# Deviations and Wx of a residual block from stacked operands, product by 1/sd on GpSimd

### What is the reference?

```python
x = x + conv_block(group_norm(x))        # two 3x3 convolutions, 64 channels, 32 images of 56x56
t = to_tokens(x)                         # (32, 3136, 64)
t = t + attn(layer_norm(t))
# feed-forward on layer_norm(t) = (t - mean) / sd over the 64 channels of a token
Wx = einsum('bti,hi->bth', layer_norm(t), W)
Wx = (Wx - mean(Wx)) * rsqrt(var(Wx) + eps) * gamma + beta
for each token: y = sigmoid(Wx[token] + y @ V.T)
t = t + ys
```

### What does the change do?

t's parts are laid on the partitions once more: a 128-row operand holds the high part of one row parity on one half and the low part of the same parity on the other, so one matmul against a weight matrix that has the centering and the W columns side by side gives D on one half of a bank and U on the other. Two matmuls (the weights' high and low part) for each of two banks replace the two of D and the three of U. The operand is filled by four DMAs from SBUF to SBUF in every turn, 64 partitions x 392 words each. ScalarE reads D and U from halves of the two banks (two squares, two copies) and rounds the square by one more copy from SBUF; the product U / sd goes from VectorE to GpSimd. The second convolution has one bank in place of two. D and U lie two turns behind the chunk, the variance three, the product four. Before the first turn VectorE builds the four weight matrices of this stage and the matrix of averages with 14 small instructions, where it took four.

```diff
@@ PSUM banks and lags @@
-        ps1, ps2, psD, psV, psU, psG = ps[0:2], ps[2:4], ps[4], ps[5], ps[6], ps[7]
+        ps1, ps2, psE, psO, psV, psW, psG = ps[0:2], ps[2], ps[3], ps[4], ps[5], ps[6], ps[7]
-        U_LAG, V_LAG, T_LAG, WX_LAG = 2, 2, 1, 3
-        DRAIN = 4
+        T_LAG, D_LAG, V_LAG, WX_LAG = 1, 2, 3, 4
+        ST_LAG = 3
+        DRAIN = 5
@@ sync: new pair_up, called behind each store of t @@
+            def pair_up(it, k):
+
+                g, n = it * SLOTS + k, k % 2
+                sp.wait_ge(t_h, g + 1)
+                need(sp, d_done, g)
+                sp.dma_start(f32(pair_hl[halves[0], 0, :]), f32(t_hi[halves[0], n, :])).then_inc(paired, 16)
+                sp.dma_start(f32(pair_hl[halves[1], 1, :]), f32(t_hi[halves[1], n, :])).then_inc(paired, 16)
+                sp.wait_ge(t_l, g + 1)
+                sp.dma_start(f32(pair_hl[halves[1], 0, :]), f32(t_lo[halves[0], n, :])).then_inc(paired, 16)
+                sp.dma_start(f32(pair_hl[halves[0], 1, :]), f32(t_lo[halves[1], n, :])).then_inc(paired, 16)
...
-                    if fetch and k < SLOTS and k % CPI == CPI - 1:
+                    if fetch and k < SLOTS and k % CPI == 1:
@@ tensor: turn @@
                     if began(it, k, V_LAG) and k - V_LAG < SLOTS:
-                        pe.wait_ge(sq_l, g - 1)
-                        need(pe, sd_done, g - 2)
-                        pe.matmul(psV[:, 0:CN], average, sq_lo[:, k % 2, :], start=True, stop=False)
-                        pe.matmul(psV[:, 0:CN], average, sq_hi[:, k % 2, :], start=False, stop=True).then_inc(v_done, 1)
+                        n = (k - V_LAG) % 2
+                        pe.wait_ge(sq_l, g - V_LAG + 1)
+                        need(pe, sd_done, g - V_LAG)
+                        pe.matmul(psV[:, 0:CN], average, sq_lo[:, n, :], start=True, stop=False)
+                        pe.matmul(psV[:, 0:CN], average, sq_hi[:, n, :], start=False, stop=True).then_inc(v_done, 1)
+                    if began(it, k, D_LAG) and k - D_LAG < SLOTS:
+                        pe.wait_ge(paired, 64 * (g - D_LAG + 1))
+                        need(pe, sq_f_done, g - D_LAG)
+                        need(pe, u_done, g - D_LAG)
+                        pe.matmul(psE[:, 0:CN], lo_even, pair_hl[:, 0, :], start=True, stop=False)
+                        pe.matmul(psE[:, 0:CN], w_even, pair_hl[:, 0, :], start=False, stop=True)
+                        pe.matmul(psO[:, 0:CN], lo_odd, pair_hl[:, 1, :], start=True, stop=False)
+                        pe.matmul(psO[:, 0:CN], w_odd, pair_hl[:, 1, :], start=False, stop=True).then_inc(d_done, 1)
                     if k < SLOTS:
                         pe.wait_ge(h_l, g + 1)
-                        need(pe, s_done, g - 1)
-                        conv(ps2[k % 2], h_hi, h_lo, 1, c * CP, CP, 0).then_inc(c2_done, 1)
-                    if began(it, k, T_LAG) and k - T_LAG < SLOTS:
-                        pe.wait_ge(t_l, g)
-                        need(pe, sq_h, g - 1)
-                        n = (k - T_LAG) % 2
-                        pe.matmul(psD[:, 0:CN], center, t_lo[:, n, :], start=True, stop=False)
-                        pe.matmul(psD[:, 0:CN], center, t_hi[:, n, :], start=False, stop=True).then_inc(d_done, 1)
-                    if began(it, k, U_LAG) and k - U_LAG < SLOTS:
-                        need(pe, wx_done, g - U_LAG)
-                        n = k % 2
-                        pe.matmul(psU[:, 0:CN], wc_lo, t_hi[:, n, :], start=True, stop=False)
-                        pe.matmul(psU[:, 0:CN], wc_hi, t_lo[:, n, :], start=False, stop=False)
-                        pe.matmul(psU[:, 0:CN], wc_hi, t_hi[:, n, :], start=False, stop=True).then_inc(u_done, 1)
+                        need(pe, s_done, g)
+                        conv(ps2, h_hi, h_lo, 1, c * CP, CP, 0).then_inc(c2_done, 1)
@@ scalar: turn, the two squares at its head go; behind conv1's evacuation @@
-                        for dst in (sq_f, sq_hi):
-                            i = act.activation(dst[:, k % 2, :], psD[:, 0:CN], ACT.Square)
-                        i.then_inc(sq_h, 1)
...
+                    if began(it, k, D_LAG) and k - D_LAG < SLOTS:
+                        n = (k - D_LAG) % 2
+                        act.wait_ge(d_done, g - D_LAG + 1)
+                        need(act, sq_l, g - D_LAG - 1)
+                        need(act, v_done, g - D_LAG - 1)
+                        need(act, wx_done, g - D_LAG - 1)
+                        for half, bank in zip(halves, (psE, psO)):
+                            i = act.activation(sq_f[half, n, :], bank[half, 0:CN], ACT.Square)
+                        i.then_inc(sq_f_done, 1)
+                        for half, bank in ((halves[1], psE), (halves[0], psO)):
+                            i = act.activation(u_t[half, n, :], bank[half, 0:CN], ACT.Copy)
+                        i.then_inc(u_done, 1)
+                        act.wait_ge(sq_f_done, g - D_LAG + 1)
+                        act.activation(sq_hi[:, n, :], sq_f[:, n, :], ACT.Copy).then_inc(sq_h, 1)
@@ gpsimd: turn; the split of the squares moves to its end @@
+                    if began(it, k, WX_LAG) and k - WX_LAG < SLOTS:
+                        n, cc, j = (k - WX_LAG) % 2, (k - WX_LAG) % CPI, (k - WX_LAG) // CPI
+                        pool.wait_ge(rs_done, g - WX_LAG + 1)
+                        pool.wait_ge(u_done, g - WX_LAG + 1)
+                        if cc == 0:
+                            need(pool, wx_out[j % 2], (it * UNROLL + j - j % 2) * 16)
+                            need(pool, wxs_done, g - WX_LAG - CPI)
+                        pool.tensor_tensor(wx_part(j, cc), u_t[:, n, :].rearrange("p (i m l) -> p i m l", i=CP, l=SEG),
+                                           rs_t[:, n, :].rearrange("p (i m l) -> p i m l", i=CP, l=SEG),
+                                           ALU.mult).then_inc(wx_done, 1)
@@ vector: turn @@
-                        dve.tensor_tensor(to, psU[:, 0:CN].rearrange(by_step, i=CP, l=SEG),
-                                          rs_t[:, n, :].rearrange(by_step, i=CP, l=SEG), ALU.mult).then_inc(wx_done, 1)
```

More of the change, by code:

```diff
@@ L73 @@
 UNIT = STOK // 2
-OPERAND_WORDS = 2 * (PAIRS + ODD_PAIRS) * PW + 2 * 2 * 2 * 3 * P + 8 * CN + 4 * P
+OPERAND_WORDS = 2 * (PAIRS + ODD_PAIRS) * PW + 2 * 2 * 2 * 3 * P + 10 * CN + 5 * P
 WORK_WORDS = SLOTS_B * STOK - OPERAND_WORDS
@@ L147, in build_program @@
         sq_hi, sq_lo = cut_r(2, CN), cut_r(2, CN)
-        center = cut_r(P)
+        pair_hl = cut_r(2, CN)
+        w_even, w_odd, lo_even, lo_odd = cut_r(P), cut_r(P), cut_r(P), cut_r(P)
         average = cut_r(P)
-        wc_hi, wc_lo = cut_r(P), cut_r(P)
         xn_f = cut(2, CP, W)
@@ L188, in build_program @@
         vt_bd = cut_e(P)
+        u_t = cut_e(2, CN)
         before = cut_e(SLOTS_ALL, SEGS + 1)
@@ L218, in build_program @@
         t_h, t_l, sq_l = sem("t_hi_ready"), sem("t_lo_ready"), sem("sq_lo_ready")
-        d_done, sq_h, v_done, sd_done = sem("d_done"), sem("sq_hi_ready"), sem("var_done"), sem("sd_done")
-        rs_done, u_done, wx_done, wxs_done = sem("rs_done"), sem("u_done"), sem("wx_done"), sem("wx_stats")
+        d_done, sq_f_done, sq_h, v_done, sd_done = sem("d_and_u_done"), sem("sq_ready"), sem("sq_hi_ready"), sem("var_done"), sem("sd_done")
+        rs_done, u_done, wx_done, wxs_done = sem("rs_done"), sem("u_copied"), sem("wx_done"), sem("wx_stats")
+        paired = sem("t_hi_and_lo_paired")
         t_out = [sem(f"t_stored{k}") for k in range(2)]
@@ L245, in build_program @@
         FILLED = 9
-        U_LAG, V_LAG, T_LAG, WX_LAG = 2, 2, 1, 3
-        DRAIN = 4
+        MATS = 14
+        T_LAG, D_LAG, V_LAG, WX_LAG = 1, 2, 3, 4
+        ST_LAG = 3
+        DRAIN = 5
         def f32(ap):
@@ L261, in rows_of, with wx_part @@
             return t[:, j * CP:(j + 1) * CP, 1:1 + W]
+        def wx_part(j, cc):
+            return wx_t[:, j % 2, :].rearrange("p (l m i) -> p i m l", l=SEG, m=PARTS // 2)[:, cc * CP:(cc + 1) * CP]
         def odd_parts(c):
@@ L369, in store_wx @@
                     sp.dma_start(to.rearrange("c l m i -> c l (m i)"),
-                                 wx_t[halves[par], n, :].rearrange("p (l k) -> p l k", l=SEG)).then_inc(wx_out[n], 16)
+                                 wx_t[halves[1 - par], n, :].rearrange("p (l k) -> p l k", l=SEG)).then_inc(wx_out[n], 16)
+            def pair_up(it, k):
[7 more added lines that the diff above has]
+                sp.dma_start(f32(pair_hl[halves[0], 1, :]), f32(t_lo[halves[1], n, :])).then_inc(paired, 16)
             def turn(it, last, fetch=False):
@@ L379, in turn @@
                         store(t_t, t_view, it, k, t_out)
+                        pair_up(it, k)
                         if k % CPI == CPI - 1 and not last:
                             load_x(it * UNROLL + k // CPI + UNROLL, k // CPI)
[L382 to L385, removed]
-                    if fetch and k < SLOTS and k % CPI == CPI - 1:
```

(62 more changed lines are left out.)

### What did one profiled run look like?

One profiled execution on the slowest core, in us unless ns is written; L12 is line 12 of the kernel. 1 busy time (PEld: TensorE's weight loads), 2 busy tenths in 40 slices (PEclk: granted clock), 3 DMA queues, 4 the chain that ended last, 5 costly groups with the idle time before them and its releaser, 6 DMA issues.

```text
span 1244.4 us, 20116 instructions
## 1 busy us (share of the span) xinstructions
PE 1177.2 (95%) x6145; PEld 1112.0 (89%) x6145; DVE 1040.8 (84%) x1372; ACT 703.8 (57%) x1441; POOL 637.4 (51%) x562
## 2 busy tenths in 40 slices
PE   5999999999999999999999999999999997999870
PEld 4999999999999999999999999999999996665540
DVE  5688888888888888888888888888889888998768
ACT  3555666555666555665555555555656553776530
POOL 3455555454545455545454545455545451059991
PEclk9999999999999999999999999999999998999885
DMA  9243444444444444444545454545452327939997
GB/s 144 50 75 70 79 71 76 76 76 75 77 77 77 77 77 77 77 77 77 128 77 124 78 126 80 118 82 117 81 121 56 95 57 248 334 116 367 420 393 307
DMA packets 363183, 156.03 MB, mean 125 GB/s; under 512 B 351712, under 2 KB 352640, under 8 KB 361088
## 3 DMA queue, kind: packets, MB, share of 16 engines
q1 hardware_dynamic: 362016, 154.96, 51.7%
q10 hardware_dynamic: 1120, 0.50, 0.2%
HBM read 78.35 MB, written 77.07 MB: 125 GB/s over the span
## 4 chain that ended last, share of the span: by engine, by line
PE 86%; DVE 4%; POOL 4%; ACT 2%; DMA 2%; issue 1%; SPq 0%; DVEq 0%; ACTq 0%
PE bank L516 68%; PE bank L602 5%; PE bank L539 2%; PE bank L550 2%; PE bank L556 2%; PE bank L549 2%; PE bank L540 2%; PE bank L554 2%; PE bank L555 2%; POOL wxB L798 1%; POOL wxA L798 1%; DVE wxB L995 1%; DMA wxB<-wx_scratch 1%; ACT wxB L719 1%; POOL extra L798 1%
## 5 line engine op out<-in xcount | busy, mean ns | idle before, releaser
L516 PE MATMUL bank<-operands 128*128 128x392 f32 (+2 forms) x4608 | 891.9, 347 | 1.3 <-POOL operands L744 1.3
L516 PEld LDWEIGHTS bank<-operands 128*128 128x128 f32 x4608 | 842.7, 188 | 8.8 <-issue 1.9
L948 DVE RECIPROCAL extra<-extra 128x392 f32<-128x392 f32 x128 | 332.2, 2595 | 106.8 <-ACT extra L694 106.4
L759 POOL TENSOR_TENSOR operands<-extra,operands 128x392 fp32r<-128x392 f32 x128 | 138.8, 1084 | 305.2 <-ACT operands L677 305.2
L666 ACT ACTIVATE work<-bank,extra 64x56 f32<-64x56 f32 (+2 forms) x192 | 110.3, 574 | 164.1 <-PE bank L516 163.6
L759 POOL TENSOR_TENSOR operands<-work,operands 128x392 fp32r<-128x392 f32 x128 | 132.3, 1033 | 114.6 <-DVE operands L913 114.6
L677 ACT ACTIVATE extra<-bank 128x392 f32<-128x392 f32 x128 | 63.6, 497 | 207.6 <-PE bank L550 207.6
L751 POOL TENSOR_TENSOR operands<-work,operands 128x392 fp32r<-128x392 f32 (+1 forms) x128 | 126.6, 989 | 90.4 <-ACT operands L666 88.9
L929 DVE BATCH_NORM_STATS2 extra<-work 128x392 f32 (+1 forms) x128 | 117.2, 916 | 14.1 <-DVE work L922 11.1
L744 POOL TENSOR_TENSOR operands<-work,operands 128x392 fp32r<-128x392 f32 x128 | 120.6, 965 | 12.0 <-ACT operands L650 12.0
L908 DVE SCALAR_TENSOR_TENSOR work<-extra,work 128x392 f32<-128x392 f32 x128 | 106.6, 833 | 13.3 <-DVE extra L901 10.6
(11 more groups left out here) (103 smaller groups left out, 1162.6 us busy)
## 6 DMA issues: line engine op xcount, KB each, us to landing
work<-x SPq DMA_DIRECT2D x64, 392.0 KB, 6.3
t_scratch<-work SPq DMA_DIRECT2D x256, 98.0 KB, 2.4
wx_scratch<-work SPq DMA_DIRECT2D x64, 392.0 KB, 5.8
wxB<-wx_scratch SPq DMA_DIRECT2D x9, 1568.0 KB, 13.2
wxA<-wx_scratch SPq DMA_DIRECT2D x7, 1568.0 KB, 9.1
wxB<-t_scratch SPq DMA_DIRECT2D x14, 784.0 KB, 10.8
wxA<-t_scratch SPq DMA_DIRECT2D x14, 784.0 KB, 9.0
out<-wxB SPq DMA_DIRECT2D x14, 784.0 KB, 7.2
```

The lines of the kernel that those rows point to most:

```text
L516: mm = pe.matmul(o[:, a - first:b - first, :], wk[:, n_conv, half, blk, dx, :], src[:, rows, dx:dx + W], start=(n == 0), stop=(n == last))
L759: pool.tensor_tensor(lo[:, n, :], whole[:, n, :], f32(hi[:, n, :]), ALU.subtract).then_inc(signal, 1)
L948: dve.reciprocal(rs_t[:, k % 2, :], sd_t[:, k % 2, :]).then_inc(rs_done, 1)
```

### What were the times without the change?

| | us |
|---|---|
| median of 3 runs | 1247.84 (1246.61 to 1248.05) |
| the profiled execution | 1246.26 |
| its span in the trace | 1244.4 |
| TensorE busy (matmuls) | 1177.2 (95%) |
| VectorE busy | 1040.8 (84%) |
| ScalarE busy | 703.8 (57%) |
| GpSimd busy | 637.4 (51%) |

### Did it help?

New time over old: 0.9894, so faster.

| | before | after |
|---|---|---|
| median, us | 1247.94 (1246.61 to 1248.78, 4 runs) | 1234.08 (1233.22 to 1236.2, 4 runs) |
| span in the trace, us | 1244.4 | 1232.0 |
| VectorE, ScalarE, GpSimd busy, us | 1040.8, 703.8, 637.4 | 960.0, 875.5, 759.1 |

The ratio is 0.9894, with a 95% interval from 0.9882 to 0.9907: 13.9 us faster. The forecast was 1229 in a range of 1222 to 1246.

A forecast was written before the change was run, and what follows sets the result against it. The prediction took TensorE to bound the convolution stage, at 182 ns a matmul. From 1248 us it took 23 for the matmuls removed and added 4 for stalls and start, giving 1229 us, range 1222 to 1246.

The forecast's parts named there:

- 4 for stalls and start: Whole run: 3 us allowed for stalls in some turns and 1 us for the longer start.
- TensorE sets the pace, 182 ns a matmul, 23 us to gain: Convolution stage: TensorE busy throughout; one matmul of 43 fewer in each of 128 turns takes 23 us off the path.
- ScalarE takes on 1.7 us a turn and stays below the pace: Each turn: four half-bank reads and a copy add 1.7 us to ScalarE's 4.6, so 6.3 of 7.6 us.
- GpSimd takes the product for 1.03 us: Each turn: GpSimd gains about 1.03 us, to about 5, and VectorE loses 0.92 us of some 6.7.
- One bank for the second convolution is enough, by about 3 us: Second convolution: VectorE's 0.53 us evacuation ends before the next one starts, with about 3 us to spare.
- The stacking DMAs are the thinnest place: Stacked operand: one buffer, shared queue; a 98 KB store lands in 2.4 us, about 7 us until the next D.
- a bad case of 1289 us: Stacking DMAs land behind x and Wx bursts, holding D 1 us in two of four turns; chance of slower 0.15.
- The drain stays about as long, since VectorE's work in it shrinks as the lag grows: End of the first stage: its length stays about the same despite the longer lag, so no time was added.

### Why was the prediction right, and where it missed?

The time after was forecast at 1229 us and is 1234.08; before it was 1247.94. The main cause of the gain is the one matmul of 43 that left each of the 128 turns. TensorE has no slack in a turn: with a matmul put back into each turn of the changed kernel the time was 1254.62 us, and with one matmul taken out of the kernel before and nothing else changed it was 1226.67 us. The main reason that the change gained 13.9 us, and not the 20.4 us of that last kernel, is the drain, the end of the first stage: from the last convolution matmul to the closing of Wx's statistics the changed kernel takes 21.9 us, where the kernel before takes 14.0, with that matmul and without it.

The forecast took off 23 us for the turns, and added 4 for stalls and start and nothing for the drain, 19 in all. The traces, whose spans differ by 12.4 us, have 22.6 for the turns with their stalls, and against it 1.6 for the start, 7.9 for the drain and 0.7 behind it. So the forecast landed within 5 us partly by luck: some 2 of the 4 us that it allowed for stalls and start weren't needed, and made up for part of the drain.

- **TensorE sets the pace, 182 ns a matmul, 23 us to gain.** Right. The 200 us from 400 to 600 hold 1099 matmuls after and 1097 before, and from the 73rd convolution matmul to the last the stretch is 22.6 us shorter for 125 matmuls fewer. The first 72 gave 1.5 us of it back: they took 15.4 us in place of 13.9, at a granted clock of 0.58 from 20 to 24 us, mostly the lower level of 1.2 GHz, where the kernel before had 1.00. The forecast had no such term. It does not go with the stacking: in the trace of the changed kernel with the product back on VectorE they took 13.9 us, and in that of the kernel before with one matmul less 15.2.
- **ScalarE takes on 1.7 us a turn and stays below the pace.** Right, and a little high. In 200 us it was busy 154 us in place of 117, 1.3 us more a turn. A half-bank read costs what a whole one does, 0.49 us; the rounding copy took 0.52 us, where 0.71 was taken from a copy with scale and shift.
- **GpSimd takes the product for 1.03 us.** Right: 1.05. That VectorE loses it gained nothing: with the product back on VectorE the time was 1233.49 us.
- **One bank for the second convolution is enough, by about 3 us.** Right: TensorE never waited for that bank, and 3.1 us were left in the median, 1.4 at least. The working was looser than that. Its own terms (3.49 us, six matmuls at 0.18, less 0.53) give 4.0, and VectorE's read of the bank does not start as the convolution ends: in the kernel before, a second convolution ended at 505.6 us and the read began at 506.19.
- **The stacking DMAs are the thinnest place; 3 us for stalls, and a bad case of 1289 us.** The place was right, the bad case did not come. A stacking DMA, one of the four a turn that lay t's parts on the partitions, landed in 2.2 us in the median, and inside the turns TensorE waited for one 0.4 us in all, though the DMA share went from 0.42 to 0.72. The 3 us allowed were 1.6 us at most, of which the kernel before had 1.5 too.
- **The drain stays about as long, since VectorE's work in it shrinks as the lag grows.** Wrong, and this is the term that was mis-sized: 0 forecast, 7.9 us measured. The forecast looked at the work of one engine. In the kernel before VectorE was busy there almost without a gap; but the chain through the other engines was as long, as the root for the last reciprocal ended at 1044.79 us and the reciprocal began at 1044.89. After, with the last convolution done, every chunk's D, square, low part, variance, root and reciprocal stand one behind another, and the hop through the queue is one more link with nothing to hide behind. With the stacking of the last chunk alone left out, the time was 1230.19 us and the drain 18.9 us, so 3.0 us are this hop. Most of these came from a neighbour: the store of the last t, issued in 1.33 us in the turns before, took 4.44 us behind a store of Wx of four times its size, and held the stacking DMAs back. With that store of Wx moved behind them the time was 1231.84 us and the drain 19.8. For the other 4.9 us the trace of the kernel without the last stacking has 3.0 before the last D and 1.9 behind it. Before it, the last D stands behind the variance of the chunk before in TensorE's order, and up to 1.2 us of this may be the hop too, as that chunk's D waited 1.21 us for its own stacking DMAs. Behind it, 1.4 us are ScalarE's five steps in place of two, and 0.5 that D and U come with four matmuls where the squares waited for two. This split is read from the trace and not shown by a run: taking ScalarE's two copies out of the way shortened the chain from D of the last chunk but one by 1.4 us in the trace, and the time (1230.0 us) not measurably.

### What carries over to other kernels?

Where one engine is busy throughout at full clock, an instruction taken from it pays its spacing in full (22.6 us for 125 matmuls here), even if other engines take on a quarter to a third more work and the DMA queue some 70% more, as long as each of them has slack in its own turn. Price the drain of a software pipeline apart from its turns: there a lag, a DMA hop or a longer step costs its latency, and what counts is the chain of one chunk through all engines, not the busy time of the busiest. An issuing queue works in order too, so a transfer that lies on the last chunk's path should not be issued right behind a large store.

### What did the runs show of the hardware?

VectorE is slower while GpSimd works. The step that makes t, with two inputs from SBUF, took 0.63 us with the product on VectorE and 0.94 us with it on GpSimd, in the mean; the cast that rounds t took 0.37 and 0.53. The view of the cast's line has least, median and greatest duration in ns, first with the product on VectorE and then with it on GpSimd:

```profile
L944 DVE CAST operands<-work x128: 364/365/368, 32.4 to 1014.9; 128x392 fp32r<-128x392 f32 x128
```

```profile
L954 DVE CAST operands<-work x128: 364/365/1016, 33.5 to 1016.2; 128x392 fp32r<-128x392 f32 x128
```

In the second trace 96 casts ran with no GpSimd instruction beside them and took 0.37 us each; the 32 with one beside them took 1.00 in the mean. The Trainium skill's page "GPSIMD Engine Reference", section "1. Specifications", says that GpSimd's SBUF interfaces are shared with VectorE and that VectorE's instructions with two SBUF inputs, or in a two-port mode, contend with it. The row of t agrees; the cast has one input, and no run shows its mode.

A DMA from SBUF to SBUF of 98 KB landed in 2.2 us in the median of 512, in a kernel whose DMA share was 0.72 in the middle. The Trainium skill's page "DMA: Bandwidth & Descriptors", section "Anatomy of one DMA — SWDGE (gpsimd) path", gives a fit of about 2.0 us plus the bytes at 436 GB/s for DMAs issued by GpSimd; an estimate from it is 2.2 us, and the trace agrees, though SyncE issued these on the hardware queue.

The matmuls of a turn start 182 ns apart in the mean at a granted clock of 1.00, most of them of 392 columns. The Trainium skill's page "TensorE: Matmul & The Clock Gate", section "Back-to-back issue gap", has N / 2.4 GHz + 2.5 ns for the isolated gap, which gives an estimate of 166 ns, and says that at large N a stream of weight loads and matmuls stays below it. The trace differs, and 182 ns is what these kernels pay.
